# A five- to six-step rounding correction in the second feed-forward stage of a macaron block

### Which function is being tuned?

```python
def act_quant(x):
    scale = 127.0 / jnp.clip(jnp.max(jnp.abs(x), axis=-1, keepdims=True), 1e-05)
    q = jnp.clip(jnp.round(x * scale), -128.0, 127.0) / scale
...
def bitlinear(x, w, b):
    xq = act_quant(rmsnorm(x))
    wq = weight_quant(w)
    return jnp.einsum('bsd,fd->bsf', xq, wq) + b
h = bitlinear(x, w1, b1)
h = jax.nn.gelu(h, approximate=False)
return bitlinear(h, w2, b2)
...
x = x + 0.5 * _L0_ffn_ref(_layernorm(x, axis=-1), ...)
x = x + _L0_attn_ref(_layernorm(x, axis=-1), ...)
x = x + 0.5 * _L0_ffn_ref(_layernorm(x, axis=-1), ...)
```

### What does the change do?

In the second feed-forward stage only (f3; f1 is as before), the rounding after the conversion to int16 is done in another way. Before, 256 is added to the scaled value, and two VectorE instructions compare and add. Now nothing is added in scaling, the conversion subtracts 2 in a ScalarE activation (Copy with a bias) in place of a plain copy, one VectorE instruction takes the remainder, and further ones each compare the remainder with a threshold and add the result to the integer: four in stA for its one chunk, five in stC for each of its four chunks. One addition on a 128x1 column goes away in stA.

```diff
+        czero = sb("czero", [128, 1], F32)
...
+                E("vector", lambda v: v.memset(czero[:], 0.0), inc=("sV", 1))
...
-        def ffn_phase(name, src_ap, dst_ap, src_tok_fn, store_toks_out, entry):
+        def ffn_phase(name, src_ap, dst_ap, src_tok_fn, store_toks_out, entry,
+                      wide=False):
...
-                        E("vector", lambda v: v.tensor_single_scalar(col(19), col(19), 256.0,
-                                                                     op=ALU.add), inc=("sV", 1))
+                        if not wide:
+                            E("vector", lambda v: v.tensor_single_scalar(
+                                col(19), col(19), 256.0, op=ALU.add), inc=("sV", 1))
                         tcols = sch.tok("sV")
                         tj["tcols"] = tcols
                         E("scalar", lambda s: s.activation(
                             zq[0][:], xt, AF.Identity, bias=col(19), scale=col(18)),
                           waits=[tcols, t2.get("zq0free"),
                                  tiles.get(j - 1, {}).get("r1")], inc=("sS", 1))
-                        E("scalar", lambda s: s.copy(qi[0][:], zq[0][:]), inc=("sS", 1))
+                        if wide:
+                            E("scalar", lambda s: s.activation(
+                                qi[0][:], zq[0][:], AF.Copy, bias=-2.0), inc=("sS", 1))
+                        else:
+                            E("scalar", lambda s: s.copy(qi[0][:], zq[0][:]), inc=("sS", 1))
                         tq1 = sch.tok("sS")
-                        E("vector", lambda v: v.scalar_tensor_tensor(
-                            zq[0][:], zq[0][:], -0.5, qi[0][:], op0=ALU.add, op1=ALU.is_ge),
-                          waits=[tq1], inc=("sV", 1))
-                        E("vector", lambda v: v.scalar_tensor_tensor(
-                            rb1[:], zq[0][:], -256.0, qi[0][:], op0=ALU.add, op1=ALU.add),
-                          waits=[tiles.get(j - 1, {}).get("tr1_done")], inc=("sV", 1))
+                        if wide:
+                            E("vector", lambda v: v.scalar_tensor_tensor(
+                                zq[0][:], zq[0][:], -2.0, qi[0][:],
+                                op0=ALU.add, op1=ALU.subtract), waits=[tq1], inc=("sV", 1))
+                            E("vector", lambda v: v.scalar_tensor_tensor(
+                                rb1[:], zq[0][:], -1.5, qi[0][:],
+                                op0=ALU.is_ge, op1=ALU.add),
+                              waits=[tiles.get(j - 1, {}).get("tr1_done")], inc=("sV", 1))
+                            for thr in (-0.5, 0.5, 1.5):
+                                E("vector", lambda v, thr=thr: v.scalar_tensor_tensor(
+                                    rb1[:], zq[0][:], thr, rb1[:],
+                                    op0=ALU.is_ge, op1=ALU.add), inc=("sV", 1))
+                        else:
+                            E("vector", lambda v: v.scalar_tensor_tensor(
+                                zq[0][:], zq[0][:], -0.5, qi[0][:], op0=ALU.add,
+                                op1=ALU.is_ge), waits=[tq1], inc=("sV", 1))
+                            E("vector", lambda v: v.scalar_tensor_tensor(
+                                rb1[:], zq[0][:], -256.0, qi[0][:], op0=ALU.add, op1=ALU.add),
+                              waits=[tiles.get(j - 1, {}).get("tr1_done")], inc=("sV", 1))
...
-                                bias=c256[:], scale=col(12)), waits=wz, inc=("sS", 1))
+                                bias=(czero[:] if wide else c256[:]), scale=col(12)),
+                              waits=wz, inc=("sS", 1))
                             wq_ = [tnext.get("r1")] if qc == 0 else []
-                            E("scalar", lambda s, p2=p2: s.copy(qi[p2][:], zq[p2][:]),
-                              waits=wq_, inc=("sS", 1))
+                            if wide:
+                                E("scalar", lambda s, p2=p2: s.activation(
+                                    qi[p2][:], zq[p2][:], AF.Copy, bias=-2.0),
+                                  waits=wq_, inc=("sS", 1))
+                            else:
+                                E("scalar", lambda s, p2=p2: s.copy(qi[p2][:], zq[p2][:]),
+                                  waits=wq_, inc=("sS", 1))
                             tq2 = sch.tok("sS")
-                            E("vector", lambda v, p2=p2: v.scalar_tensor_tensor(
-                                zq[p2][:], zq[p2][:], -0.5, qi[p2][:],
-                                op0=ALU.add, op1=ALU.is_ge), waits=[tq2], inc=("sV", 1))
-                            tok = E("vector", lambda v, qc=qc, p2=p2, j=j: v.scalar_tensor_tensor(
-                                gbuf[j % 2][:, qc * 1024:(qc + 1) * 1024], zq[p2][:], -256.0,
-                                qi[p2][:], op0=ALU.add, op1=ALU.add),
-                              waits=[t2.get("trg_done")] if qc == 0 else [], inc=("sV", 1))
+                            gb = gbuf[j % 2][:, qc * 1024:(qc + 1) * 1024]
+                            if wide:
+                                E("vector", lambda v, p2=p2: v.scalar_tensor_tensor(
+                                    zq[p2][:], zq[p2][:], -2.0, qi[p2][:],
+                                    op0=ALU.add, op1=ALU.subtract), waits=[tq2],
+                                  inc=("sV", 1))
+                                E("vector", lambda v, p2=p2, gb=gb: v.scalar_tensor_tensor(
+                                    gb, zq[p2][:], -1.5, qi[p2][:],
+                                    op0=ALU.is_ge, op1=ALU.add),
+                                  waits=[t2.get("trg_done")] if qc == 0 else [],
+                                  inc=("sV", 1))
+                                for thr in (-0.5, 0.5, 1.5):
+                                    E("vector", lambda v, p2=p2, gb=gb, thr=thr:
+                                      v.scalar_tensor_tensor(
+                                        gb, zq[p2][:], thr, gb,
+                                        op0=ALU.is_ge, op1=ALU.add), inc=("sV", 1))
+                                tok = E("vector", lambda v, p2=p2, gb=gb:
+                                        v.scalar_tensor_tensor(
+                                    gb, zq[p2][:], 2.5, gb,
+                                    op0=ALU.is_ge, op1=ALU.add), inc=("sV", 1))
+                            else:
+                                E("vector", lambda v, p2=p2: v.scalar_tensor_tensor(
+                                    zq[p2][:], zq[p2][:], -0.5, qi[p2][:],
+                                    op0=ALU.add, op1=ALU.is_ge), waits=[tq2], inc=("sV", 1))
+                                tok = E("vector", lambda v, p2=p2, gb=gb: v.scalar_tensor_tensor(
+                                    gb, zq[p2][:], -256.0, qi[p2][:],
+                                    op0=ALU.add, op1=ALU.add),
+                                  waits=[t2.get("trg_done")] if qc == 0 else [], inc=("sV", 1))
...
-                      p3_stores, entry_toks())
+                      p3_stores, entry_toks(), wide=True)
```

### Where does the old version spend its time?

The page is one execution under the profiler, slowest core; times in us unless marked ns, Lnnn a source line. Parts: engine busy times, 40 slices in busy tenths (PEclk is TensorE's granted clock), DMA queues, the critical chain, the costliest instruction groups (busy, mean ns, idle before and its releaser), DMA issues.

```text
span 15127.3 us, 93515 instructions; the slowest of 8 cores (15088.9 to 15127.3 us)
## 1 busy us (share of the span) xinstructions
PE 5446.7 (36%) x25251; PEld 2483.4 (16%) x25251; DVE 6653.3 (44%) x11581; ACT 4536.5 (30%) x4866; POOL 0.2 (0%) x4
## 2 busy tenths in 40 slices
PE   0001333333333333333444443333333333333334
PEld 0000111111111111111122221111111111111111
DVE  4343444444444444444333333444444444444444
ACT  1111222222222222222566663222222222222222
POOL 0000000000000000000000000000000000000000
PEclk9999777777777777777666666777777777777777
DMA  3123000000000000000100001000000000000000
GB/s 97 50 65 93 12 12 14 12 11 12 12 12 14 11 12 12 12 14 9 41 34 34 34 34 66 14 11 12 11 12 12 14 12 11 12 12 13 13 11 10
DMA packets 168285, 341.69 MB, mean 23 GB/s; under 512 B 93882, under 2 KB 94034, under 8 KB 163667
## 3 DMA queue, kind: packets, MB, share of 16 engines
q1 hardware_dynamic: 167764, 335.72, 6.7%
HBM read 214.04 MB, written 121.63 MB: 22 GB/s over the span
## 4 chain that ended last, share of the span: by engine, by line
DVE 38%; PE 30%; ACT 19%; issue 8%; DMA 2%; DVEq 2%; SPq 1%; ACTq 0%
PE f_po L660 14%; PE f_pm L528 10%; DVE f_bnh L601 5%; DVE f_zq L585 4%; DVE f_g L588 4%; ACT f_gs L650 4%; DVE colp L559 4%; PE f_pt L642 2%; ACT f_h L547 2%; DVEq L80 2%; PE g_pg L848 1%; DMA p_wld<-L_ffn_w 1%; DVE f_xb L671 1%; DVE f_h L539 1%; ACT f_zq L578 1%
## 5 line engine op out<-in xcount | busy, mean ns | idle before, releaser
L528 PE MATMUL f_pm<-f_w1T,f_r1T 128*128 128x512 bf16 x8192 | 2054.6, 415 | 5860.5 <-DVE f_h L539 5661.5
L660 PE MATMUL f_po<-f_w2T,f_gs 128*128 128x512 bf16 x8192 | 2096.8, 402 | 1216.9 <-ACT f_gs L650 1216.9
L528 PEld LDWEIGHTS f_pm<-f_w1T,f_r1T 128*128 128x128 bf16 x8192 | 841.4, 105 | 7032.9 <-issue 6267.4
L671 DVE SCALAR_TENSOR_TENSOR f_xb<-f_po,colp,f_xb 128x512 f32<-128x512 f32 x256 | 192.2, 751 | 3453.2 <-PE f_pt L500 3331.4
L650 ACT COPY f_gs<-f_pt 128x512 bf16<-128x512 bf16 x1024 | 599.1, 585 | 2316.0 <-PE f_pt L642 2297.2
L539 DVE SCALAR_TENSOR_TENSOR f_h<-f_pm,colp,b1c 128x512 f32<-128x512 f32 x1024 | 769.2, 751 | 1063.6 <-PE f_pm L528 890.4
L660 PEld LDWEIGHTS f_po<-f_w2T,f_gs 128*128 128x128 bf16 x8192 | 755.4, 100 | 2184.4 <-issue 1514.9
L578 ACT ACTIVATE f_zq<-f_h,c,colp 128x1024 f32<-128x1024 f32 x512 | 634.9, 1240 | 985.9 <-DVE colp L565 887.3
L585 DVE SCALAR_TENSOR_TENSOR f_zq<-f_zq,f_qi 128x1024 f32<-128x1024 f32 x512 | 627.6, 1226 | 400.8 <-ACT f_qi L582 332.9
L601 DVE BATCH_NORM_STATS2 f_bnh<-f_h 128x6 f32<-128x512 f32 x1024 | 710.9, 694 | 107.9 <-DVE f_bnh L601 2.8
L588 DVE SCALAR_TENSOR_TENSOR f_g<-f_zq,f_qi 128x1024 bf16<-128x1024 f32 x512 | 627.7, 1226 | 55.4 <-DVE f_zq L585 1.4
(11 more groups left out here) (145 smaller groups left out, 6044.8 us busy)
## 6 DMA issues: line engine op xcount, KB each, us to landing
p_wld<-L_ffn_w SPq DMA_DIRECT2D x64, 512.0 KB, 4.4
p_wld<-L_ffn_w SPq DMA_DIRECT2D x16, 2048.0 KB, 8.5
f_xb<-L_attn_x SPq DMA_DIRECT2D x64, 512.0 KB, 3.8
xs<-f_xb SPq DMA_DIRECT2D x64, 512.0 KB, 2.6
g_xb<-xs SPq DMA_DIRECT2D x64, 512.0 KB, 5.7
xs<-g_xb SPq DMA_DIRECT2D x64, 512.0 KB, 4.4
f_xb<-xs SPq DMA_DIRECT2D x64, 512.0 KB, 3.3
y<-f_xb SPq DMA_DIRECT2D x64, 512.0 KB, 2.6
```

What stands on the lines that cost most here:

```text
L528: E("tensor", lambda t, f=f, k=k, bank=bank, j=j: t.matmul(bank[:], r1T[:, k * 256 + (j % 2) * 128: k * 256 + (j % 2) * 128 + 128], w1T[:, ...
L660: E("tensor", lambda t, fc=fc, n=n, pi=pi, half=half: t.matmul(po[n][:], gstg2[half][:, pi * 128:(pi + 1) * 128], w2T[:, fc * D + n * 512: ...
```

### How fast was the old version?

| | |
|---|---|
| time, median of 3 runs | 15142.3 us (15134.56 to 15147.16) |
| profiled execution | 15128.83 us, span 15127.3 us |
| VectorE busy (DVE) | 6653.3 us, 44% |
| TensorE busy (PE) | 5446.7 us, 36% |
| ScalarE busy (ACT) | 4536.5 us, 30% |
| DMA, mean rate | 23 GB/s |
| chain that ended last, by engine | DVE 38%, PE 30%, ACT 19%, issue 8% |

### What was expected?

VectorE's dependent chain in stC and stA, for which TensorE waits, was taken to bound each f3 tile. 25.0 us of instructions plus 0.4 of conversion, 64 x 25.4 = 1626 us more, gave 16768 us, range 16700 to 16830.

### Did it help?

Run time went up by 11.5%.

| | before | after |
|---|---|---|
| time, median | 15142.43 us (15129.28 to 15164.21) | 16879.14 us (16871.81 to 16893.86) |
| ratio | | 1.1147, 95% interval 1.1135 to 1.1159 |
| span of the profiled execution | 15127.3 us | 16885.8 us |
| VectorE busy | 6653.3 us | 8132.5 us |
| TensorE busy | 5446.7 us | 5586.1 us |

The kernel got 1736.7 us slower. The prediction had the direction and the main cause, but 1626 us as the size; the time lies 49 us above the upper end of its range.

The account below looks back on a forecast made before the run.

Parts of the forecast that it names:

- the main cause: stC and stA of f3: 19 more dependent VectorE instructions, not overlapped with the products, lengthen each tile by 25.0 us.
- a comparison with a bf16 operand runs at the rate of the others: Added VectorE comparisons in f3: a bf16 operand leaves the rate the same, 1.23 us as for int16 and float32 operands.
- the wait for the second product: VectorE's 25.39 us wait a tile in f3: hiding the work there would leave 15140 us; within 0.2%: chance 0.01.
- The exposed conversion: First chunk of stC and stA: conversion as activation takes 1240 ns, not 1045; 2 x 0.2 = 0.4 us more a tile.
- TensorE comes out of a long idle stretch already, so its work should keep its length.: TensorE in f3, idle 44.88 us before emptying of the first PSUM buffer: its work should not get longer.

### Why was the prediction right in direction and short in size?

**Main cause, as forecast.** The change adds 19 VectorE instructions a tile to the part of the loop in which TensorE waits for VectorE. This chain of dependent VectorE work went from 46.49 to 71.58 us, 25.09 us a tile; the forecast was 19 x 1.33 - 0.27 = 25.0 us. Over 64 tiles it is 1606 of the 1737 us by which the kernel got slower. That a comparison with a bf16 operand runs at the rate of the others held: 1.23 us each, 1.33 us from start to start.

**That the place decides, not VectorE's time.** The prediction said that the wait for the second product, 25.39 us, could not take the work because the order of issue puts it elsewhere. With 16 VectorE instructions of the same form put into just that wait, the kernel before took 15135.1 us against 15132.2: 21.2 us of VectorE work a tile for nothing.

**The exposed conversion, too large.** The prediction took ScalarE's new conversion, an activation to int16, for 1240 ns, as the scaling to float32 takes, and put 0.4 us a tile on it. It measured 1056 ns against 1045 of the cast, 0.02 us a tile; 24 us of the sum were not there.

**The step that failed: "TensorE comes out of a long idle stretch already, so its work should keep its length."** It looked at the long idle stretch before a tile's first matrix product and overlooked a second, short one: TensorE stands idle for 3.51 us between the first transposes of a tile and the second product. In or just after it the granted clock may fall from 2.4 to 1.2 GHz. Before, that happened in 33 of the 61 tiles measured, after the change in all 61, and the second product went from 24.82 to 26.73 us on average; the first product with GELU added 0.25 us. 64 x 2.16 = 138 us, which the forecast had at zero. 1626 - 24 + 138 = 1740 us, against 1737 measured.

**Why the clock fell more often.** Not because TensorE's idle stretch before the first product grew from 45 to 70 us. With six tiny VectorE instructions more in the changed kernel, 1.6 us a tile, that stretch grew again, yet the clock fell in 6 of 61 tiles only and the kernel took 16793.7 us instead of 16879.1. What counts is where a tile stands to the moments at which the granted clock changes; the tile's length sets that, and a change of length can move it. The traces show the place. Take the time from the last rise of the granted clock, which lies in the first product, to the start of the second product, on the profiled core of the four kernels that have the 3.51 us (before, before with the 16 instructions in the wait, after, after with the six tiny ones). In the 112 tiles that kept the full clock it is 11.76 to 12.31 us; in the 132 that lost it, it is either 11.19 to 11.73 or 12.32 to 13.17 us. Before the change the tiles lie from 11.96 to 12.86 us and straddle the upper edge. After it they lie below 11.67 or above 12.57, on either side of that range. With the six instructions most are back inside.

And with the 3.51 us filled to 0.61 us by transposes whose output nobody reads, the clock fell in no tile: the changed kernel took 16671.8 us and the kernel before 15042.9, 1628.9 us apart, which is VectorE's chain (1606 us) and a little of the first product. So the part of the 138 us that lies in the second product, 64 x 1.91 = 122 us, is shown to be the clock's. The other 16 us, of the first product, did not go away with the filling and had no run of their own; in the traces the granted clock is low for 5.37 us of that stretch after the change and for 4.73 us before, and from tile to tile the stretch's length follows that time (correlation 1.00 and 0.96). Why just these places keep the full clock stays open.

The Trainium skill, "TensorE: Matmul & The Clock Gate", section "HAM oscillation — how this bites in real kernels", says that long enough idle gaps between groups of matmuls send the clock back to half rate and that the next group starts slow. The trace agrees, with blocks of 3.57 us where 1.89 is usual; but the length of the gap alone did not decide here, since the same 3.51 us did it in 33, 61 and 6 of 61 tiles in three kernels. The same page of the Trainium skill, in "Part 1: The HAM clock gate", says that the window in which the chip watches TensorE is free-running and is not reset when the kernel starts. That the six tiny instructions changed the number of falls fits that.

### What carries over to other kernels?

In a relay of two engines, first find in which engine's turn the added work lies: 21 us a tile cost nothing in VectorE's wait, and 25 us cost their full length in its turn. Then look at the granted clock of every stretch of TensorE, not at its mean: where tiles with and without a fall of the clock take turns, a change elsewhere can shift all of them to one side, so give the forecast a range of the number of tiles times the difference of the two kinds (here 64 x 2.6 = 166 us from the windows of the kernel before). Even this is not a bound: 28 of 61 tiles still had the full clock, worth 76 us at 2.6 us each, but the second product lost 122 us, because half of the falls became longer as well. A short idle stretch that the clock does not survive can be filled with matmuls that nobody needs: in one of the two feed-forward stages of the kernel before that gave 0.64%.

### Unexpected of the hardware

- Adding six VectorE instructions a tile made the changed kernel faster by about 0.4% (ratios to the kernel before 1.1102 and 1.1147, intervals apart).
- 28 transposes in a row ran at 62 ns each (1.73 us), while a group of four is shown with 0.39 us; a price from short groups was 1.6 times too high.
- In the changed kernel, half filling the idle stretch before the second product (1.95 us left) still let the clock fall in 19 of 61 tiles; at 0.61 us left it fell in none.
- ScalarE's conversion of 128x1024 from float32 to int16 by activation took 1056 ns, the scaling of the same size to float32 1240 ns. The scaling also reads its scale and its bias from 128x1 columns where the conversion has constants; which of the differences counts, no run shows.
